# Order of TensorE's work in level 0 of a head turn: the first keys' projection before the decay logits

## What was changed

In level 0 of turns 0, 1 and 2, `k0` stands before both decayed products of level 1 (behind `kt0` where there is one), `g0` between them, and `g1` behind. `g0` moves from bank 6 to bank 5, where `kt0`, `g1` and `k1` are also. The last turn has its own list, and the work ahead of turn 0 its own order and banks. What is computed stays the same.

```diff
-FIRST = [(["g0"], ["g1"], ["k0"]), (["k1"], [], ["q0"]), (["gt0"], ["q1"], []), (["gt1"], ["v0"], ["vt0"]),
+FIRST = [(["k0"], ["g0"], ["g1"]), (["k1"], [], ["q0"]), (["gt0"], ["q1"], []), (["gt1"], ["v0"], ["vt0"]),
...
-SCHEDULE = [(["kt0", "g0"], ["g1"], ["k0"]), (["k1"], [], ["q0"]), ([], ["q1"], []), ([], ["v0"], ["vt0"]),
+SCHEDULE = [(["kt0", "k0"], ["g0"], ["g1"]), (["k1"], [], ["q0"]), ([], ["q1"], []), ([], ["v0"], ["vt0"]),
...
-ITEM_BANK = {"kt0": 5, "g0": 6, "g1": 5, "k0": 6, "k1": 5, "q0": 6, "q1": 5, "v0": 6, "vt0": 5, "vt1": 5, "v1": 6,
+ITEM_BANK = {"kt0": 5, "g0": 5, "g1": 5, "k0": 6, "k1": 5, "q0": 6, "q1": 5, "v0": 6, "vt0": 5, "vt1": 5, "v1": 6,
```

## What the kernel has to compute

```python
q = l2norm(silu(conv4(x @ Wq)))         # conv4: causal, four taps
k = l2norm(silu(conv4(x @ Wk)))
v = silu(conv4(x @ Wv))
beta = sigmoid(x @ Wb)
g = -exp(A_log) * softplus(x @ Wf1 @ Wf2 + dt_bias)   # the decay logits
def step(S, inp):
    S = S * exp(g_t)[..., None]
    kv = einsum('bhk,bhkv->bhv', k_t, S)
    S = S + einsum('bhk,bhv->bhkv', k_t, (v_t - kv) * b_t)
    o_t = einsum('bhk,bhkv->bhv', q_t, S) * scale
```

## Where the time went without the edit

| | before |
|---|---|
| median of 3 runs | 368.28 us (367.71 to 369.45) |
| profiled execution | 369.2 us, slowest core's span 367.3 us |
| TensorE matmul busy | 338.7 us (92%) |
| VectorE busy | 252.9 us (69%) |
| ScalarE busy | 181.4 us (49%) |
| GpSimd busy | 158.3 us (43%) |
| TensorE's share of the chain that ended last | 72% |

### Its profile

The page is one execution under the profiler, slowest core; times in us unless marked ns, Lnnn a source line. Parts: engine busy times, 40 slices in busy tenths (PEclk is TensorE's granted clock), DMA queues, the critical chain, the costliest instruction groups (busy, mean ns, idle before and its releaser), DMA issues.

```text
span 367.3 us, 6340 instructions; the slowest of 8 cores (363.6 to 367.3 us)
## 1 busy us (share of the span) xinstructions
PE 338.7 (92%) x2121; PEld 298.7 (81%) x2121; DVE 252.9 (69%) x688; ACT 181.4 (49%) x380; POOL 158.3 (43%) x291
## 2 busy tenths in 40 slices
PE   6998999999997998889999999899988999899996
PEld 5787888888867887778889689787787988789995
DVE  3665454534598998978899697998777563554643
ACT  2331221111588468765759767597741863333110
POOL 8611121000005975737768349575299554003000
PEclk9999999999998999999999999999999999989999
DMA  6999997200025101322100510000101399100000
GB/s 174 301 283 314 321 275 199 83 0 1 3 45 155 30 0 38 91 104 62 26 3 2 172 59 0 3 0 3 57 1 59 96 298 265 39 2 0 2 2 14
DMA packets 13679, 32.87 MB, mean 89 GB/s; under 512 B 3408, under 2 KB 7248, under 8 KB 12112
## 3 DMA queue, kind: packets, MB, share of 16 engines
q1 hardware_dynamic: 13648, 32.47, 30.2%
HBM read 32.34 MB, written 0.13 MB: 88 GB/s over the span
## 4 chain that ended last, share of the span: by engine, by line
PE 72%; DVE 12%; ACT 9%; issue 4%; POOL 2%; DVEq 0%; POOLq 0%; ACTq 0%
PE pb L1655 9%; PE pb L1744 8%; PE pb L1890 7%; PE pb L1775 6%; PE pb L1657 4%; PE pb L1759 4%; PE pb L1573 3%; PE pb L1681 3%; PE pb L1680 3%; PE pb L1642 2%; DVE arena L1359 2%; PE pb L1918 2%; DVE arena L1426 2%; ACT arena L787 2%; PE pb L1667 2%
## 5 line engine op out<-in xcount | busy, mean ns | idle before, releaser
L647 POOL TENSOR_TENSOR arena<-arena 128x256 f32<-128x256 f32 x56 | 40.0, 735 | 47.2 <-ACT arena L915 28.9
L1426 DVE SCALAR_TENSOR_TENSOR arena<-pb,arena 128x255 f32<-128x255 f32 (+2 forms) x144 | 50.7, 423 | 7.3 <-ACT arena L854 7.3
L1744 PE MATMUL pb<-arena 128*128 128x192 f32 x224 | 47.4, 337 | 0.8 <-POOL arena L626 0.8
L623 POOL TENSOR_TENSOR arena<-arena 128x256 f32<-128x256 f32 x56 | 38.9, 695 | 16.4 <-PE pb L1744 16.4
L1655 PE MATMUL pb<-arena 128*128 128x256 f32 (+1 forms) x192 | 39.5, 328 | 1.1 <-DVE arena L1138 1.1
L1890 PE MATMUL pb<-xnT,arena 128*128 128x256 f32 (+1 forms) x192 | 38.3, 345 | 0.6 <-ACT xnT L706 0.6
L1744 PEld LDWEIGHTS pb<-arena 128*128 128x128 f32 x224 | 36.4, 193 | 2.5 <-POOL arena L626 2.0
L1775 PE MATMUL pb<-arena 128*128 128x128 f32 x192 | 32.5, 288 | 5.9 <-ACT arena L787 5.7
L1775 PEld LDWEIGHTS pb<-arena 128*128 128x128 f32 x192 | 26.9, 190 | 12.6 <-ACT arena L787 10.3
L1890 PEld LDWEIGHTS pb<-xnT,arena 128*128 128x128 f32 x192 | 31.6, 190 | 3.6 <-ACT xnT L706 0.9
L1655 PEld LDWEIGHTS pb<-arena 128*128 128x128 f32 x192 | 30.9, 191 | 4.2 <-issue 1.5
(11 more groups left out here) (223 smaller groups left out, 739.9 us busy)
## 6 DMA issues: line engine op xcount, KB each, us to landing
arena<-expert_w SPq DMA_DIRECT2D x12, 1088.0 KB, 18.9
arena<-head_w SPq DMA_DIRECT2D x4, 1536.0 KB, 8.9
arena<-expert_scale SPq DMA_DIRECT2D x12, 320.0 KB, 14.9
arena<-gate_w SPq DMA_DIRECT2D x4, 514.0 KB, 4.0
arena<-out_w SPq DMA_DIRECT2D x4, 512.5 KB, 4.7
arena<-route_w SPq DMA_DIRECT2D x12, 144.0 KB, 13.4
arena<-head_w SPq DMA_DIRECT2D x4, 256.0 KB, 4.0
shw<-shared_gu SPq DMA_DIRECT2D x1, 704.0 KB, 6.8
```

The costliest lines, as they stand in the source:

```text
L623: nc.gpsimd.tensor_tensor(k2[:, :, 0:2 * nb], k2[:, :, 0:2 * nb], first.unsqueeze(3).broadcast_to([P, 2, 2 * nb, m]), ALU.mult).then_inc(S ...
L647: nc.gpsimd.tensor_tensor(r2, r2, by.unsqueeze(3).broadcast_to([P, QH, nb, m]), ALU.mult).then_inc(S["kr_scaled"], 1)
L1426: V.scalar_tensor_tensor(out=whole, in0=shifted_in, scalar=small[:, hp, h, 4 * z + i:4 * z + i + 1], in1=whole, op0=ALU.mult, op1=ALU.add) ...
L1744: last = MM(bank[:, hh].rearrange("p z (n m) -> p z n m", m=m), krp[l % 2][:, h, :], later, start=True, stop=True)
```

## Expected

TensorE was taken to bound the turn where the change acts: a turn loses 0.55 us and wins back up to 0.2, net 0.35 to 0.4, in turns 1 and 2, summing to 0.8 us; 369.0 us expected, range 367.4 to 370.6.

## Timing with the edit

Change in run time: +0.57%.

| | before | after |
|---|---|---|
| median | 368.79 us (7 runs) | 370.73 us (7 runs) |
| ratio | | 1.0057 (1.0039 to 1.0074), 1.4 to 2.7 us longer |
| profiled execution | 369.2 us, slowest span 367.3 us | 370.57 us, slowest span 368.7 us |
| TensorE matmul busy | 338.7 us | 340.0 us |
| VectorE's idle time ahead of the convolutions, all turns | 7.3 us | 4.0 us |

A forecast was written before the change was run, and what follows sets the result against it.

The forecast's parts named there:

- two terms: Turns 1 and 2, bank 5: g1's wait for g0's emptying, 0.4 us, and k1's wait for g1's, 0.15 us more.
- That TensorE bounds levels 0 and 1 of turns 1 and 2: Where the change acts TensorE bounds the turn; in turn 1's level 0 its groups follow one another without a gap.
- the earlier convolution of k0 would win little: VectorE: k0's convolution starts about a microsecond sooner, but VectorE would then only wait for the growth.
- up to 0.2 us a turn is won back, from VectorE's lateness: VectorE at the growth: some 0.2 us of lateness is all that can be won in a turn.
- g1's wait for the emptying of g0 costs 0.4 us: Bank 5: emptying 0.86 us plus 0.2 us handovers, only a 0.67 us product between; 0.4 us of TensorE stall.
- k1's wait for the emptying of g1 costs 0.15 us: Bank 5: k1 waits for g1's emptying behind a product of about 0.9 us; 0.15 us more.
- turn 0 costs nothing, as VectorE's two convolutions hide the waits: Turn 0: VectorE runs two convolutions without a pause, 4.71 us, starting after the masks, and hides the stall.
- The rival: g1's emptying delays pack, copy and level 1's masks; three turns lose about 1 us each, 371.3 us; slower by over 0.5%: 0.13.
- the turns' loss is the time's loss: Whole kernel: net 0.35 to 0.4 us counted in turns 1 and 2, sum 0.8 us, expected time 369.0 us.

## Afterwards

### Why the prediction was wrong: right mechanism, two terms too small

**The main cause.** The new order puts two decay-logit groups, g0 and g1, and then the keys k1 one after another into PSUM bank 5. Each must wait until ScalarE has emptied the one before it, which takes 0.84 us plus handovers, and the TensorE work between them is shorter. In turns 1 and 2, where TensorE otherwise has next to no gap, this costs 0.81 us a turn, against 0.17 us that the new order saves. Shown by a run that kept the new order and moved only g1 to bank 4 in those turns: the distance from one turn's diagonal product to the next fell from 49.92 to 49.11 us (before the change 49.28), and the kernel took 0.9973 (0.9957 to 0.9988) of the time before, where the change took 1.0057 (1.0039 to 1.0074). The wait itself is a semaphore in the program. The Trainium skill, "PSUM — Partial Sum Buffer", section "PSUM bank collisions raise a hardware error", has the rule behind it: two engines may not be in the same bank and the same 32 partitions at once, so semaphores guard the bank (or the bank and these partitions) and not the address. The trace agrees in that g1 starts at 174.59 us, after ScalarE's two instructions on g0's bank ended at 174.53; no run here let them meet.

**That TensorE bounds levels 0 and 1 of turns 1 and 2: right.** Its delay of 0.63 us at the growth (8.26 us from the start of level 0's items, against 7.63) was still there at the next diagonal product, 49.92 against 49.28 us.

**That the earlier convolution of k0 would win little: right in effect.** In turn 1 it started at 175.01 instead of 176.18 us, and VectorE then waited 1.73 us for the growth. Over all turns its idle time ahead of the convolutions fell from 7.3 to 4.0 us and that ahead of subtracting growths rose from 12.0 to 15.0 us: the wait moved.

**That up to 0.2 us a turn is won back, from VectorE's lateness: right size, wrong place.** With g1 in bank 4 and so all bank waits gone, the stretch from level 0 to the growth took 7.45 us against 7.63 before. The 0.18 us are TensorE's own. The prediction took its groups for gapless, but before the change g1 already waited for ScalarE to empty the transposed keys `kt0`, also in bank 5: it started 0.75 us after the decayed product instead of 0.68, and lasted until the next group 0.97 us instead of 0.86, together 0.18. The first decayed product's weight load waited too, 0.16 us for GpSimd, but its matmuls started only 0.01 us late. In the new order k0 stands ahead of these groups, and these two waits are gone.

**That g1's wait for the emptying of g0 costs 0.4 us: the stall right, the whole too small.** g1 started 1.09 us after the decayed product instead of 0.68, which is 0.41. But the product then followed 0.97 us later instead of 0.86: a group that could not load its first weights ahead is longer by 0.1 us. Together 0.52.

**That k1's wait for the emptying of g1 costs 0.15 us: the same miss.** It came to 0.18 us of later start and 0.10 of a longer group. A run with g0 instead of g1 in bank 4, which leaves only this wait, had distances of 49.40 us, 0.29 above the run with neither. So the loss a turn was 0.81 us and not 0.55, and net 0.64, where 0.35 to 0.4 was forecast.

**That turn 0 costs nothing, as VectorE's two convolutions hide the waits: borne out.** g1 and k1 wait there too, but the growth is ready before VectorE has ended its taps, and from their start to the next diagonal product the kernels before and after take the same 40.50 to 40.52 us on five cores and 41.01 to 41.03 on three; ahead of it the difference is below 0.1 us. With the change in turn 0 alone the kernel took 1.0014 (1.0000 to 1.0027) of the time before, and with the change in turns 1 and 2 alone 1.0054 (1.0033 to 1.0074), which is the whole.

**The rival, that ScalarE's emptying of g1 holds up the copy ahead of growth and the masks come late, for 371.3 us: its time lies nearer to the measured one than the forecast's, but its mechanism did not act.** In turn 1 the copy came later than before, and still ended at 177.43 us, before the growth's weight load at 178.26, which followed k1's without idle time. The masks were later too, but ended at 175.21 us, ahead of the product's weight load at 175.34, which followed g1's without idle time. And turn 0 lost nothing, where the rival has it lose 1 us.

**That the turns' loss is the time's loss: not borne out, cause open.** The turns give 2 x 0.64 = 1.28 us, and with the change in turns 1 and 2 alone the mean span of the eight cores grew by 1.29. But the time is that of the slowest core, and that one grew by 1.84 us there and by 2.0 us with the whole change (369.00 against 367.00 us, standard errors 0.27 and 0.14). The cores differ by up to 1.6 us in the second ffn for another reason than the change (last section). In the profile before, the two cores that reached it last did not lose these 1.6 us, but the third, 0.14 us behind, did, and was the slowest; in the profile after the last one lost them. Whether the change made such a meeting more frequent or the samples did is open: the difference between the mean and the slowest core, 1.3 us before and 1.74 after, is small beside the scatter of single runs.

**The sum of the misses.** The forecast was 369.0 us and the result 370.73, just outside the range that ended at 370.6. Of the 1.73 us, 0.48 come from the two waits for bank 5, which brought the net loss of the two turns to 1.28 us instead of 0.8; their price is the step of the mechanism that failed. 0.51 are the base: the forecast started from 368.28 us, the median of three runs, and the kernel before came to 368.79 over seven. 0.66 are the open part above, and 0.08 is rounding. The turns' 1.28 us on either base, 369.6 or 370.1 us, would have stayed inside the range.

### What to carry to other kernels

- Before moving a group, list who uses its PSUM bank right before and right after it: between two groups in one bank there must be as much other TensorE work as the emptying takes, here 0.84 us and about 0.25 us of handovers (both waiting groups started 1.09 us after the group between), and a group of 0.68 us is not enough. Moving one group to a bank that is idle for these two microseconds took the 0.81 us of waits out of each turn, and the kernel went from 0.57% slower than before to 0.27% faster; 0.09% of this gain is seen in the two turns' distances, the rest is not explained.
- Price a stall on a full engine by the distances between group starts, and add what the stalled group is longer. The idle time printed before the row was 0.25 us where the start slipped by 0.41 and the whole cost was 0.52.
- When the times scatter by a microsecond, measure a change of half of one by the distance of two fixed instructions on every core; in turns 1 and 2 it agreed within 0.04 us in each kernel, where in turn 0 it scattered by 0.9 us before the change. Take both times from the same number of runs: three runs put the kernel before 0.5 us lower than seven did.

### What the runs showed of the hardware that was not expected

A TensorE group of level 0 or 1 whose first weight load had to wait until it began together with the first matmul was longer by 0.10 to 0.11 us: four matmuls of 256 columns took 1.13 instead of 1.02 us, eight took 1.99 instead of 1.89 us. Where the load waited but still began 0.08 us ahead of the matmuls, the group was longer by only 0.03 us (0.87 instead of 0.84). The Trainium skill, "TensorE: Matmul & The Clock Gate", section "Step-by-step: what each phase is for", says that weight loads are pulled ahead so that the next tile's load runs under this tile's matmul. The trace agrees: the load of k1 began at 176.66 us under the product, ahead of its matmul at 176.77, in the run without waits, and both began at 176.65 in the kernel after, where the load had waited.

Some cores show a lower granted clock early in the second ffn. The table by stretches (its columns are us, then busy time and count of TensorE, weight load, VectorE, ScalarE and GpSimd, then granted clock, DMA share and GB/s), kernel before, core 3:

```profile
315.00:330.00 15.00, 12.61 (x80) 11.06 (x80) 8.86 (x36) 4.34 (x14) 0.56 (x1) 0.89 0.01 2
```

and core 0 of the same execution:

```profile
315.00:330.00 15.00, 12.61 (x90) 11.04 (x91) 9.35 (x36) 4.66 (x14) 0.56 (x1) 1.00 0.01 2
```

Equally busy, core 3 got 80 matmuls done at a clock of 0.89 where core 0 did 90 at 1.00. From the last diagonal product to the end core 3 took 102.28 us and core 0 100.74. A clock that is 0.89 over the stretch is a mixture of the 2.4 and the 1.2 GHz levels; shorter stretches of core 3 show where:

```profile
318.00:321.00 3.00, 1.44 (x10) 0.85 (x8) 1.42 (x8) 0.79 (x3) 0.56 (x1) 1.00 0.01 3
321.00:324.00 3.00, 2.99 (x15) 2.95 (x16) 1.52 (x7) 0.36 (x2) 0.00 (x0) 0.55 0.00 0
```

From 321 to 324 us the clock was 0.55, so nearly all of it at the lower level, and just ahead of that, from 318 to 321, TensorE had been busy for only 1.44 of 3 us; from 290 to 315 it had been 24.01 of 25 us. But core 0 was busy for only 1.57 of these 3 us and kept its clock of 1.00. In the profiled executions four of eight cores took 102.1 us or more over this distance before, two after, one with g1 in bank 4, five with g0 in bank 4, two with the change in turn 0 alone and three with it in turns 1 and 2 alone; the others took 100.7 to 100.9. What decides which core it hits is not settled here.
